# One transformer-like layer on one core: every engine's list of items placed in a new order

**Trace summary.** The page is one execution under the profiler, slowest core; times in us unless marked ns, Lnnn a source line. Parts: engine busy times, 40 slices in busy tenths (PEclk is TensorE's granted clock), DMA queues, the critical chain, the costliest instruction groups (busy, mean ns, idle before and its releaser), DMA issues.

```text
span 728.6 us, 20516 instructions
## 1 busy us (share of the span) xinstructions
PE 686.6 (94%) x7232; PEld 539.7 (74%) x7232; DVE 557.2 (76%) x1719; ACT 527.7 (72%) x1629; POOL 360.7 (49%) x410
## 2 busy tenths in 40 slices
PE   4997978999999999999999999999998899899997
PEld 3965656667877788767876788777875677788897
DVE  4387999799777987698868978698859977786531
ACT  2133679678894898578875898578875889898863
POOL 3103877374448455554448454645459457832100
PEclk9598998999999999999999999999999999999999
DMA  7032500300031000500041001400050000000000
GB/s 285 2 84 86 146 4 24 86 21 1 2 90 55 2 1 11 134 3 1 2 106 39 1 3 32 112 2 1 2 107 23 2 2 11 29 17 1 17 8 8
DMA packets 33587, 28.50 MB, mean 39 GB/s; under 512 B 4288, under 2 KB 29008, under 8 KB 33104
## 3 DMA queue, kind: packets, MB, share of 16 engines
q1 hardware_dynamic: 33184, 27.19, 13.3%
q10 hardware_dynamic: 304, 0.01, 0.0%
HBM read 23.90 MB, written 3.29 MB: 37 GB/s over the span
## 4 chain that ended last, share of the span: by engine, by line
PE 76%; DVE 7%; issue 3%; ACT 2%; POOL 2%; DVEq 0%; ACTq 0%; POOLq 0%
PE ps_M L1312 45%; PE ps_z L1464 8%; PE ps_S L1451 6%; PE ps_S L1436 5%; PE ps_M L1496 4%; PE ps_M L1365 4%; PE ps_S L1420 2%; DVE sb_sm L1185 2%; DVE sb_hAl L1024 1%; PE ps_M L1395 1%; POOL sb_biasm L707 1%; DVE sb_nmx L1192 1%; PE ps_M L1389 1%; POOL sb_sm L715 1%; ACT sb_hAh L865 0%
## 5 line engine op out<-in xcount | busy, mean ns | idle before, releaser
L830 ACT ACTIVATE sb_sm<-sb_sm,sb_nmx 128x65 f32<-128x65 f32 (+3 forms) x512 | 178.4, 354 | 18.1 <-DVE sb_nmx L1192 17.9
L715 POOL TENSOR_TENSOR sb_sm<-sb_sm,sb_rden 128x128 f32<-128x128 f32 (+3 forms) x128 | 91.9, 726 | 148.2 <-DVE sb_rden L1196 147.8
L707 POOL TENSOR_TENSOR sb_biasm<-sb_bias,sb_maskn 128x128 f32<-128x128 f32 (+3 forms) x128 | 116.1, 921 | 14.9 <-issue 8.9
L697 POOL TENSOR_TENSOR sb_rq<-sb_qss,sb_mhalf 128x16 f32<-128x16 f32 x32 | 93.4, 2939 | 55.0 <-DVE sb_qss L1169 55.0
L1185 DVE SCALAR_TENSOR_TENSOR sb_sm<-ps_S,sb_rq,sb_biasm 128x65 f32<-128x65 f32 (+3 forms) x512 | 112.2, 294 | 10.0 <-PE ps_S L1436 5.7
L830 ACT ACTIVATION_READ_ACCUMULATOR sb_sm<-sb_sm,sb_nmx 128x1 f32 x512 | 98.2, 192 | 0.0
L1464 PEld LDWEIGHTS ps_z<-sb_wout,sb_oT 128*128 128x128 f32 x512 | 64.9, 193 | 8.8 <-ACT sb_oT L842 5.0
L842 ACT ACTIVATE sb_oT<-ps_S,sb_cols 128x256 f32<-128x256 f32 x128 | 52.3, 468 | 26.3 <-PE ps_S L1451 22.3
L1464 PE MATMUL ps_z<-sb_wout,sb_oT 128*128 128x128 f32 x512 | 69.4, 282 | 0.0
L1312 PE MATMUL ps_M<-sb_hAh,sb_h1h 128*128 128x512 f32 (+1 forms) x144 | 56.2, 390 | 4.5 <-DVE sb_hAl L1024 3.9
L1192 DVE TENSOR_REDUCE sb_nmx<-sb_sm 128x4 f32<-128x132 f32 (+3 forms) x128 | 59.5, 474 | 0.2
(11 more groups left out here) (267 smaller groups left out, 1698.1 us busy)
## 6 DMA issues: line engine op xcount, KB each, us to landing
sb_hA<-routes SPq DMA_DIRECT2D x48, 128.0 KB, 4.8
sb_vrep<-values SPq DMA_DIRECT2D x16, 256.0 KB
sb_xg<-in_xT SPq DMA_DIRECT2D x8, 256.0 KB, 4.3
sb_xs<-in_x SPq DMA_DIRECT2D x8, 256.0 KB, 4.1
sb_qs<-in_xT SPq DMA_DIRECT2D x1, 2048.0 KB, 10.0
sb_hA<-in_h SPq DMA_DIRECT2D x2, 1024.0 KB, 6.9
out_y<-sb_res SPq DMA_DIRECT2D x7, 256.0 KB, 3.4
values<-sb_vs SPq DMA_DIRECT2D x16, 64.0 KB
```

Source lines behind the costliest of these rows:

```text
L697: pool.tensor_tensor(rq[:, cut], qss[:, cut], mhalf[:], ALU.pow).then_inc(q_rnorm.sem, 1)
L707: pool.tensor_tensor(masked_bias(j % 4)[:, :, 1:wide], relative(bias0, i), maskn[:, j // 4, 0:wide - 1].unsqueeze(1).broadcast_to([128, 4, ...
L715: pool.tensor_tensor(p, p, stat(rden, g, j).unsqueeze(2).broadcast_to([128, 4, wide - 1]), ALU.mult)\
L830: ins = act.activation(p[:, t], p[:, t], ACT.Exp, bias=least[:, t:t + 1], accum_out=total[:, t:t + 1])
```

**Old kernel.**

| what | value |
|---|---|
| median of 3 runs | 730.12 us (729.04 to 730.14) |
| the profiled execution, its own time | 730.58 us |
| span of the profile | 728.6 us |
| TensorE matmul busy | 686.6 us (94%) |
| VectorE busy | 557.2 us (76%) |
| ScalarE busy | 527.7 us (72%) |
| GpSimd busy | 360.7 us (49%) |

**Task.**

```python
x = x + attn(moe(x, cond_64, ...), W_qkv, b_qkv, ln_w, ln_b)
x = x + ffn(cond2(x, mask, ..., null_kv=cond_64, ...), w1_w, w1_s, ...)
# moe: softmax routing, top 2 of 8, leaky(x @ w_gate) * (x @ w_up) @ w_down, plus a shared expert
# attn: scores = q @ k.T / scale, times a causal band of 32; out = layer_norm(scores @ v)
# cond2: xn = ln(x); q = l2norm(xn @ Wq), k = l2norm(xn @ Wkv); softmax(8 q k.T + bias(MLP of positions)) @ v
#        with one null key and value; ln(out @ Wout, g_out)
# ffn: h = silu(x @ w1.T) * (x @ w2.T); gelu(h @ h1.T); gelu(h @ h2.T); h @ w3.T
```

**Modification.** It replaces the lists of all engines in all passes but a few of the small ones. The items, their sizes and what they wait for stay as they are, with one exception: GpSimd's null-bias copy (`nb`) now stands behind the first masked biases, and it therefore signals a new semaphore, on which VectorE's first score waits. The diff for the fill, and for TensorE's first and steady passes (the other lists are reordered in the same way; ScalarE, VectorE, GpSimd and the DMA queue too):

```diff
--- before.py
+++ after.py
@@ -58,124 +58,123 @@
     "pe fill": """
-        warm.0 lg.0 warm.1-4 pb.0 lg.1-3 pb.1 lg.4-5 rw.0 lg.6-7 exp.0 pb.2 exp.1-2 pb.3 exp.3-4 down.0 warm.5
-        qkv.0 scores.0 warm.6 mix.0 warm.7-17 fl.0 xnT.0 fl.1-2 wr.0 q.0 kv.0 q.1-4 qs.0-3 q.5-7 kT.0 qs.4-7
-        warm.18-21
+        lg.0 warm.0-2 pb.0-1 warm.3-6 rw.0 lg.1-2 exp.0-1 lg.3-4 exp.2 pb.2 lg.5-7 pb.3 exp.3-4 down.0 qkv.0
+        scores.0 mix.0 warm.7 fl.0-1 warm.8-10 fl.2 warm.11-13 xnT.0 warm.14 wr.0 warm.15-16 q.0 kv.0 q.1-4
+        qs.0-3 q.5-7 kT.0 warm.17 qs.4-7 warm.18-21
     """,
     "pe start": """
-        rw.0 exp.0 sim.0-1 exp.1-3 sim.2 exp.4 down.0 sim.3 qkv.0 scores.0 mix.0 sim.4 PV.0 sim.5 z.0 sim.6
-        xnT.0 z.1 kv.0 PV.1 q.0 sim.7 q.1 z.2-3 q.2-3 PV.2 q.4-5 z.4 PV.3 z.5 qs.0-2 q.6 qs.3 q.7 z.6 qs.4-7
-        kT.0 z.7
+        rw.0 exp.0 sim.0-1 exp.1-3 sim.2 exp.4 down.0 sim.3-4 qkv.0 scores.0 mix.0 PV.0 sim.5-6 z.0 xnT.0 PV.1
+        q.0 z.1 sim.7 z.2 kv.0 q.1 PV.2 z.3 q.2-3 z.4 PV.3 q.4 qs.0-3 q.5-7 z.5 qs.4-7 kT.0 z.6-7
     """,
     "pe steady": """
         sim.0 exp.0-3 sim.1 exp.4 down.0 zT.0 sim.2-3 qkv.0 l1.0 sim.4 l1.1 sim.5 l1.2-3 scores.0 l2.0-3 mix.0
-        PV.0 l3.0-1 sim.6-7 l3.2 xnT.0 l3.3 z.0 kv.0 q.0 z.1 q.1 PV.1 l4.0 q.2 z.2 PV.2 q.3-4 qs.0-3 q.5-7 z.3
-        kT.0 qs.4-7 z.4 PV.3 z.5-7
+        PV.0 l3.0-2 sim.6-7 xnT.0 l3.3 kv.0 z.0 q.0 z.1 PV.1 l4.0 PV.2 q.1-2 z.2 q.3-4 qs.0-3 q.5-7 z.3 qs.4-7
+        kT.0 z.4 PV.3 z.5-7
     """,
     "act fill": """
-        xh.0 rx.0 pb.0-1 wh.0 rw.0 pb.2 ph.0 exp.0 ph.1 pb.3 exp.1-2 rx.1 exp.3-4 pb.4 down.0 qkv.0 ph.2 fl.0
-        ln2.0 xnT.0 fl.1 ph.3 q.0 wr.0 fl.2 q.1-3 kd.0 q.4-7 kT.0
+        wh.0 xh.0 rx.0 ph.0 pb.0-1 rw.0 exp.0 pb.2 exp.1 pb.3 exp.2 ph.1 exp.3 rx.1 pb.4 exp.4 ph.2 down.0 qkv.0
+        fl.0 ph.3 ln2.0 fl.1-2 xnT.0 wr.0 q.0-3 kd.0 q.4-7 kT.0
     """,
     "dve fill": """
-        cg.0 pb.0 rt.0 x0.0 pb.1 rt.1-4 rw.0 pb.2 wl.0 pb.3 rt.5 exp.0-3 rt.6 exp.4 pl.0 rt.7 down.0 rt.8 qkv.0
-        scores.0 nk.0 pl.1 mix.0 ln1.0 rt.9 nk.1 pl.2 maskn.0 xnT.0 pl.3 q.0 kv.0 q.1-3 vs.0 q.4-5 xl.0 q.6-7
-        ssq.0 ssc.0
+        cg.0 pb.0 rt.0 x0.0 pb.1 rt.1-4 rw.0 pl.0 wl.0 pb.2 exp.0 pb.3 exp.1 nk.0 exp.2 rt.5 exp.3 pl.1 rt.6
+        exp.4 rt.7 down.0 xl.0 rt.8 maskn.0 qkv.0 scores.0 mix.0 pl.2 ln1.0 rt.9 xnT.0 pl.3 nk.1 q.0 kv.0 q.1-4
+        vs.0 q.5-7 ssq.0 ssc.0
     """,
     "pool fill": """
-        pb.0-1 ln1.0 xb.0 nb.0 nk.0 ln2.0 bias+.0 kv.0 bias+.1-3 qn.0-3
+        pb.0-1 ln1.0 xb.0 ln2.0 bias+.0 nk.0 kv.0 bias+.1-2 nb.0 qn.0 bias+.3 qn.1-3
     """,
...
@@ -401,7 +400,7 @@
         s_toep, s_toepl, nb_loaded = sem("toep_stored"), sem("bias_loaded"), sem("nb_loaded")
         const, first_const = sem("const"), sem("first_const")
         pa, pd, pp, pg = sem("pro_act"), sem("pro_dve"), sem("pro_pe"), sem("pro_pool")
-        null_sum, null_rstd = sem("null_sum"), sem("null_rstd")
+        null_sum, null_rstd, null_bias_ready = sem("null_sum"), sem("null_rstd"), sem("null_bias_ready")
         cg_ready, logits, routed, route_exp = sem("cg_ready"), sem("logits"), sem("routed"), sem("route_exp")
         flipped, bias0_ready = sem("flipped"), sem("bias0_ready")
         v_stored, v_spread = Signal("v_stored", 32), [Signal("v_spread" + n, 16) for n in "01"]
@@ -658,7 +657,8 @@
             def null_bias(g, k):
                 pool.wait_ge(nb_loaded, 4 * 16)
                 for u in range(4):
-                    pool.tensor_copy(masked_bias(u)[:, :, 0], nb[:])
+                    ins = pool.tensor_copy(masked_bias(u)[:, :, 0], nb[:])
+                ins.then_inc(null_bias_ready, 1)
 
             def rsqrt(which, ln, n):
                 def part(g, k):
@@ -1175,6 +1175,8 @@
                 dve.wait_ge(q_rnorm.sem, q_rnorm.at(g, k + 1))
                 dve.wait_ge(bias_ready.sem, bias_ready.at(g, 2 * n + 2))
                 dve.wait_ge(p_turned.sem, p_turned.at(g, 2 * (n - RING) + 2))
+                if (g, n) == (0, 0):
+                    dve.wait_ge(null_bias_ready, 1)
                 for odd in range(2):
                     dve.wait_ge(sim_psum.sem, sim_psum.at(g, 2 * n + odd + 1))
                     first = 0
```

More of the change, by code:

```diff
@@ L71 @@
         sim.0 exp.0-3 sim.1 exp.4 down.0 zT.0 sim.2-3 qkv.0 l1.0 sim.4 l1.1 sim.5 l1.2-3 scores.0 l2.0-3 mix.0
-        PV.0 l3.0-1 sim.6-7 l3.2 xnT.0 l3.3 z.0 kv.0 q.0 z.1 q.1 PV.1 l4.0 q.2 z.2 PV.2 q.3-4 qs.0-3 q.5-7 z.3
-        kT.0 qs.4-7 z.4 PV.3 z.5-7
+        PV.0 l3.0-2 sim.6-7 xnT.0 l3.3 kv.0 z.0 q.0 z.1 PV.1 l4.0 PV.2 q.1-2 z.2 q.3-4 qs.0-3 q.5-7 z.3 qs.4-7
+        kT.0 z.4 PV.3 z.5-7
     """,
     "pe seventh": """
-        sim.0 exp.0-1 sim.1 exp.2-3 sim.2 exp.4 down.0 sim.3-4 zT.0 qkv.0 scores.0 l1.0-2 sim.5 l1.3 mix.0 PV.0
-        l2.0 sim.6 l2.1-2 z.0 PV.1 xnT.0 l2.3 q.0-1 sim.7 q.2 z.1 q.3 kv.0 q.4 qs.0-3 q.5-6 z.2 q.7 z.3 qs.4-7
-        l3.0 PV.2 l3.1 z.4 PV.3 z.5 kT.0 z.6-7
+        sim.0-1 exp.0 sim.2 exp.1-4 down.0 sim.3 zT.0 sim.4 qkv.0 scores.0 l1.0 sim.5 l1.1-3 mix.0 PV.0 l2.0
+        sim.6 l2.1 z.0 l2.2 xnT.0 PV.1 z.1 q.0 sim.7 q.1-2 l2.3 q.3 kv.0 q.4 qs.0-3 q.5 z.2 q.6-7 z.3 qs.4-7
+        l3.0 PV.2 l3.1 PV.3 z.4-5 kT.0 z.6-7
     """,
     "pe last": """
-        sim.0 l3p.2 sim.1-2 l3p.3 zT.0 sim.3-4 l4p.0 l1.0 PV.0 l1.1 z.0 l1.2-3 sim.5-6 z.1 l2.0-2 PV.1 l2.3
-        sim.7 l3.0 z.2-3 l3.1-3 zTd.0 PV.2 l4.0 l1d.0 z.4-5 l1d.1-3 PV.3 l2d.0-1 z.6 l2d.2-3 z.7 l3d.0-1
+        sim.0-2 l3p.2-3 sim.3-4 zT.0 l4p.0 l1.0 PV.0 l1.1 z.0 l1.2-3 z.1 l2.0 sim.5-6 l2.1-2 PV.1 l2.3 z.2 sim.7
+        l3.0-1 z.3 l3.2-3 zTd.0 l4.0 l1d.0 PV.2 l1d.1-2 z.4-5 l1d.3 PV.3 l2d.0-3 z.6-7 l3d.0-1
     """,
@@ L87 @@
     "act fill": """
-        xh.0 rx.0 pb.0-1 wh.0 rw.0 pb.2 ph.0 exp.0 ph.1 pb.3 exp.1-2 rx.1 exp.3-4 pb.4 down.0 qkv.0 ph.2 fl.0
-        ln2.0 xnT.0 fl.1 ph.3 q.0 wr.0 fl.2 q.1-3 kd.0 q.4-7 kT.0
+        wh.0 xh.0 rx.0 ph.0 pb.0-1 rw.0 exp.0 pb.2 exp.1 pb.3 exp.2 ph.1 exp.3 rx.1 pb.4 exp.4 ph.2 down.0 qkv.0
+        fl.0 ph.3 ln2.0 fl.1-2 xnT.0 wr.0 q.0-3 kd.0 q.4-7 kT.0
     """,
     "act start": """
-        xh.0 ph.4 rw.0 exp.0-2 ex.0 exp.3-4 ex.1-2 down.0 ex.3 qkv.0 ex.4-5 ph.5 ex.6 PV.0 ex.7 PV.1 ex.8 ln2.0
@@ L93 @@
-        xnT.0 ex.9-11 PV.2 ex.12 q.0 PV.3 q.1 ex.13 q.2 ex.14-15 PV.4-5 q.3 PV.6 kd.0 q.4-5 PV.7 q.6-7 kT.0
+        xh.0 ph.4 rw.0 exp.0-2 ex.0 exp.3 ex.1 exp.4 ex.2-3 down.0 ex.4 qkv.0 ex.5-6 ph.5 ex.7 PV.0 ex.8 PV.1
+        ex.9 ln2.0 ex.10 xnT.0 ex.11 PV.2 ex.12-13 q.0 PV.3 ex.14-15 PV.4-5 q.1-3 PV.6 q.4-7 kd.0 PV.7 kT.0
     """,
     "act steady": """
-        xh.0 exp.0-2 ex.0 exp.3 ex.1 exp.4 ex.2 down.0 zT.0 ex.3 qkv.0 ex.4 l1.0-1 h1.0-1 l1.2-3 h1.2-3 ex.5-7
-        l2.0-1 h2.0-1 l2.2 h2.2 l2.3 h2.3 ex.8 PV.0 ex.9 PV.1 ex.10 l3.0 ln2.0 l3.1 xnT.0 l3.2-3 ex.11 q.0
@@ L98 @@
-        ex.12-13 q.1 PV.2-3 ex.14-15 q.2 PV.4 q.3 kd.0 q.4-7 PV.5 kT.0 PV.6-7
+        xh.0 exp.0-3 ex.0 exp.4 ex.1-2 down.0 zT.0 ex.3 qkv.0 ex.4 l1.0-1 h1.0-1 l1.2-3 h1.2-3 ex.5-7 l2.0-1
+        h2.0-1 l2.2 h2.2 l2.3 h2.3 ex.8-9 PV.0 ex.10 l3.0-1 PV.1 ln2.0 l3.2 xnT.0 l3.3 ex.11 q.0 ex.12 PV.2
+        ex.13 PV.3 ex.14-15 q.1-2 PV.4 q.3-7 kd.0 PV.5 kT.0 PV.6-7
     """,
     "act seventh": """
-        xh.0 exp.0-2 ex.0-1 exp.3-4 ex.2-3 down.0 ex.4 zT.0 qkv.0 ex.5-6 l1.0-1 h1.0-1 l1.2-3 h1.2 ex.7 h1.3
@@ L102 @@
-        PV.0 ex.8-10 l2.0 PV.1 ln2.0 l2.1 h2.0 l2.2 xnT.0 PV.2 h2.1-2 l2.3 q.0-2 PV.3 q.3 ex.11 q.4-5 h2.3 q.6-7
-        ex.12-14 kd.0 ex.15 PV.4-5 l3.0 PV.6-7 kT.0 l3.1
+        xh.0 exp.0-3 ex.0-1 exp.4 ex.2-3 down.0 zT.0 ex.4 qkv.0 ex.5-6 l1.0-1 h1.0-1 l1.2-3 ex.7 h1.2-3 PV.0
+        ex.8-9 PV.1 ex.10 l2.0 h2.0 ln2.0 l2.1 h2.1 xnT.0 PV.2 l2.2 q.0-1 h2.2 PV.3 q.2 l2.3 q.3 ex.11 q.4 h2.3
+        q.5-7 ex.12-15 PV.4-5 l3.0 kd.0 l3.1 PV.6-7 kT.0
     """,
     "act last": """
-        ex.0-3 zT.0 l3p.2-3 ex.4-6 l1.0 PV.0 l1.1 h1.0-1 l1.2 PV.1 l1.3 h1.2-3 ex.7-10 l2.0-1 h2.0-1 PV.2 l2.2
@@ L107 @@
-        h2.2 PV.3 l2.3 h2.3 l3.0 ex.11-14 l3.1-3 ex.15 zTd.0 PV.4-5 l1d.0 h1d.0 l1d.1-2 h1d.1-2 l1d.3 h1d.3 PV.6
-        l2d.0 PV.7 l2d.1 h2d.0-1 l2d.2 h2d.2 l2d.3 h2d.3 l3d.0-1
+        ex.0-3 l3p.2-3 ex.4 zT.0 ex.5-6 l1.0 PV.0 l1.1 h1.0-1 l1.2 PV.1 l1.3 h1.2-3 ex.7-10 l2.0 h2.0 PV.2 l2.1
+        h2.1 PV.3 l2.2-3 h2.2-3 ex.11-13 l3.0-3 zTd.0 ex.14-15 l1d.0 PV.4 l1d.1 h1d.0 PV.5 h1d.1 l1d.2 h1d.2
+        l1d.3 h1d.3 l2d.0 h2d.0 l2d.1 PV.6 h2d.1 PV.7 l2d.2 h2d.2 l2d.3 h2d.3 l3d.0-1
     """,
@@ L110 @@
     "act drain": """
-        zT.0 l3p.2-3 l1.0-1 h1.0-1 l1.2-3 h1.2-3 l2.0 h2.0 l2.1-2 h2.1-2 l2.3 h2.3 l3.0-3
+        zT.0 l3p.2-3 l1.0-1 h1.0-1 l1.2-3 h1.2-3 l2.0 h2.0 l2.1 h2.1 l2.2 h2.2 l2.3 h2.3 l3.0-3
     """,
     "dve fill": """
-        cg.0 pb.0 rt.0 x0.0 pb.1 rt.1-4 rw.0 pb.2 wl.0 pb.3 rt.5 exp.0-3 rt.6 exp.4 pl.0 rt.7 down.0 rt.8 qkv.0
-        scores.0 nk.0 pl.1 mix.0 ln1.0 rt.9 nk.1 pl.2 maskn.0 xnT.0 pl.3 q.0 kv.0 q.1-3 vs.0 q.4-5 xl.0 q.6-7
-        ssq.0 ssc.0
```

(55 more changed lines are left out.)

**Effect.** New time over old: 0.9835, so faster.

The changed kernel takes 717.71 us (median of 4 runs, 716.03 to 719.96) beside 730.13 us (729.04 to 730.39): ratio 0.9835 with a 95% interval of 0.98 to 0.9869, or 12.4 us less. Its profiled execution took 719.08 us with a span of 717.1 us.

The account below looks back on a forecast made before the run. The prediction took TensorE to bound the long middle, with gains only where it idles or runs at its lower level. It summed 730.1 - 4 - 2 - 1 = 723 us, range 714.5 to 731.

Parts of the forecast that it names:

- The fill, predicted at -4 us: Fill: fillers keep TensorE busy, its rate doubles earlier, and weights split first let experts start before most logits; -4 us.
- The clock half: Fill, 18.0 to about 34 us: TensorE works at the slow rate; 8 us at twice the rate would save 4.
- The first pass, predicted at -2 us: 100 to 144.2 us, TensorE busy 36.29 of 44.20: an order partly shortens chains across VectorE and GpSimd; -2 us.
- A steady pass "can give back at most 0.9 us": Long middle: TensorE busy 79.97 of 80.85 us a pass, so at most 0.9 us each; nothing counted.
- The seventh pass, predicted at -1 us: Seventh pass, TensorE busy 76.11 of 80.50 us: an order partly shortens chains across VectorE and GpSimd; -1 us.
- The null-bias copies, predicted at 0: Copies leave GpSimd's layer-norm stretch, but it still has to wait for the statistics there; 0.
- The way to the slower side: Middle passes: one misjudged wait each, five lose 1.3 us each, fill gives only 3; about 733.6 us; slower overall 0.15.

Follow-up runs that it names:

- without the bridge: Changed kernel with four filler items (16 matmuls) moved behind `mix`, so nothing bridges the wait for the load: 719.54 us, ratio 0.9843 to the kernel before.

**Why the prediction came out right, and where it did not.**

The measured 717.7 us lies in the predicted range of 714.5 to 731, 5.3 us below the 723 us that were called likeliest. The direction and the two places named for the gain, the fill and the first pass, were right. Both terms were too small, the term for the steady passes was put at nothing and is not, and the one for the seventh pass was too large. That the sum still fell in the range is owed to the range's width.

- **The fill, predicted at -4 us, as TensorE's clock rises earlier and the experts start before most logits.** In the two profiled executions xnT (the transposes ahead of the second attention's projections, late in the fill) starts 4.3 us earlier (59.68 and 63.98 us), and with the new fill lists alone the kernel took 724.8 us beside 730.7, 5.9 less (interval 3.9 to 7.7). The clock half is what the runs show: in the kernel before, TensorE works at 1.2 GHz for 17.1 us between 18 us and the fill's down projection, in the changed kernel for 6.8. Half of the difference is 5.1 us, and the down projection starts 5.2 us earlier (36.34 and 41.53 us). The same estimate gives the start in six other profiled executions to within 0.8 us, so of the order itself hardly anything is left. What keeps the clock up is shown in part. With the fillers in place of the 3.9 us wait for the load, three executions had 0, 6.8 and 10.2 us at the lower level, and with these fillers moved away one had 12.6; but the kernels' times, 717.7 and 719.5 us, do not tell the two apart. The Trainium skill, in "TensorE: Matmul & The Clock Gate", Part 1 on the HAM clock gate, says that the number of slow matmuls at the start differs from run to run of the same kernel. The traces agree: the same fill lists had the down projection at 32.60, 36.34 and 37.33 us in three executions, and the changed kernel's four times spread over 3.9 us.

- **The first pass, predicted at -2 us, as an order shortens waits across VectorE and GpSimd in part.** It is -2.8 us between down projections (60.2 to 57.4 us), from shorter waits of TensorE behind xnT, almost all of them for VectorE, which add up to 3.7 us in the old kernel and 0.9 in the changed one. Those 2.8 us hide a lower clock: at nearly the same granted clock (0.92 and 0.91) the old lists took 61.25 us and the new ones 57.4, which is 3.8. It belongs to the lists and not to the earlier start: with the new lists in the first and the steady passes and the old fill, the stretch was 57.1 us and the kernel took 723.1 us, 7.5 less than 730.6. With new lists in the steady passes alone the stretch was 61.4 us at a granted clock of 0.89 (0.94 in the kernel before), so that lengthening says nothing against the lists.

- **A steady pass "can give back at most 0.9 us", and nothing was counted there.** This step failed. Each pass fell by 0.65 us (80.85 to 80.20), and the new steady lists alone took the kernel to 727.6 us, 3.1 less than 730.7. TensorE's idle time of 0.9 us in five passes is 4.5 us, larger than the fill's term, and a wait of 0.73 us a pass for a VectorE subtraction stood in it. The bound does not hold either: moving one 0.4 us transpose behind that subtraction in the old kernel took it to 724.3 us, 6.4 less, with passes of 79.84 us, which is 1.0 us less. TensorE's busy time fell too, from 79.97 to 79.60 us, so part of what counted as busy had been waiting. The mechanism is on VectorE and GpSimd. VectorE's subtraction of two 128x512 tensors takes 0.68 us alone, but took 1.20 and 1.77 us where GpSimd's normalization and masked bias were already running when it started. In the changed kernel the pair takes 1.4 to 1.5 us and not 2.9, as GpSimd's masked biases lie elsewhere. Putting the transpose back there cost nothing that the times resolve (719.2 us, passes of 80.16). No run moved GpSimd's items alone, so that they are the cause is read from the traces. The Trainium skill, in "GPSIMD Engine Reference", section 1 on specifications, states that GpSimd shares its SBUF interfaces with VectorE and contends with VectorE instructions that have two SBUF inputs. This is such an instruction, and the trace agrees (1.20 and 1.77 us beside 0.68).

- **The seventh pass, predicted at -1 us.** From the fifth steady pass's down projection to the end the profiles differ by 2.1 us (252.7 and 250.6), but little of that is the lists behind the steady passes. The remainder of the fifth steady pass is in it. And in the old kernel's execution TensorE ran one group of 32 matmuls at the lower level (5.43 us at 636.01, where three executions with the same lists there ran it in 3.84). An execution with new lists in the first and the steady passes, old ones behind them and no such slow group took 251.0 us for this stretch. So these lists bring about 0.4 us in the traces, and no run gives their time by itself.

- **The null-bias copies, predicted at 0.** No run moved them alone, so their term stays open.

The main cause of the 12.4 us is thus two things of about equal size: the fill (5.9 us alone), by TensorE's clock, and the first and the steady passes together (7.5 us alone), by shorter waits of TensorE for VectorE. The two add up to 13.4 us, within the interval of the 12.4 us that were measured (9.6 to 14.6).

The result went below the likeliest case because the steady term, 3.1 us, was left out and the fill had 2 us more than counted. The way to the slower side that the prediction named, a new wait in every steady pass, is real but small: a wait of 0.55 us for xnT did appear in each pass. It matches why the new steady lists gain less (0.65 us a pass) than the single moved transpose (1.0 us), as TensorE's busy time is 79.6 us in both.

**What to carry to other kernels.**

An engine that is 99% busy in a repeated pass still has something to give: multiply the last recorded wait by the number of passes before writing it off, and look at what made the releasing instruction late. The idle time is no upper bound, as busy time can hide waiting. Where the same instruction has two durations in one trace, look at what GpSimd does at that moment, and at which of the two started first; moving either of them away from the other can be worth more than a new order of the bottleneck's own list. Before a stretch that grew or shrank is put down to an order, compare its granted clock: the first pass took 60.2 us at 0.94 and 61.25 us at 0.92 with the same lists. Judge a change that acts through the clock by several executions, since its level changes from one to the next.

**What the runs showed of the hardware.**

- A VectorE subtraction of two SBUF tensors of 128x512 took 0.68 to 0.69 us alone in the kernel before. Where a GpSimd normalization or masked bias was already running when it started, it took 0.72 to 1.77 us in the steady passes of the runs and ended 0.54 to 0.56 us after that GpSimd instruction. Where it started first it took 0.66 us, and GpSimd's instruction was the longer one: a normalization of 128x384 took 1.18 us and not 0.83, a masked bias of 128x512 1.73 us and not 1.27.
- TensorE's busy time in a steady pass fell from 79.96 to 79.6 us with the same 867 matmuls at the same granted clock of 1.00. So part of what the profile shows as a busy TensorE is waiting: in the old kernel a matmul started at 252.49 us where the pattern of 0.23 us would have had it at 252.19, with no wait recorded.
- A granted clock of 1.00 can be a missing record: without the bridge it was shown as 1.00 from 18 to 34 us, with no record before 28.2 us, while 512-column matmuls were 0.43 us apart until 28 us, the spacing of the lower level, and 0.23 us apart from there on.
